# The last attention layer of a four-layer tower as a pipeline: attention of one chunk in pieces between the next chunk's projections

### What is the reference?

```python
def _rope(t, cos, sin):
    t = t.reshape(*t.shape[:-1], 2, D // 2)
    t1, t2 = (t[..., 0, :], t[..., 1, :])
    return jnp.concatenate([t1 * cos - t2 * sin, t1 * sin + t2 * cos], axis=-1)
xq = (x @ wq + bq).reshape(B, S, H, D)
xk = (x @ wk + bk).reshape(B, S, KV, D)
xv = (x @ wv + bv).reshape(B, S, KV, D)
q = _rope(xq, cos, sin)
k = jnp.repeat(_rope(xk, cos, sin), REP, axis=2)
v = jnp.repeat(xv, REP, axis=2)
scores = jnp.einsum('bqhd,bkhd->bhqk', q, k) / jnp.sqrt(jnp.float32(D))
probs = jax.nn.softmax(scores.astype(jnp.float32), axis=-1)
out = jnp.einsum('bhqk,bkhd->bqhd', probs, v).reshape(B, S, E)
...
h = h + _L3_attn_ref(_layernorm(h, axis=-1), L3_attn_wq, L3_attn_bq, L3_attn_wk, L3_attn_bk, L3_attn_wv, L3_attn_bv)
```

### Which lines change?

The layer's stage becomes a pipeline. The first chunk's projections run alone; then the attention of each chunk is cut into pieces (10 iterations of 6 places, as the values of a group follow two iterations behind its scores), and the next chunk's projections, cut into quarters of a tile (6 matmuls), rotations, the two layer-norm means and the turning of the values, are dealt out over these places on all engines by a table of assumed costs. The last chunk's attention runs alone. To hold two chunks at once, inputs, queries, keys and values have two buffers each. The projections now use one bank of PSUM (four before), the rotations, means and turned values share one, and the transposed probabilities use one (two before). A rotation is now two multiplications on GpSimd (by cosine and by sine) and two fp32 matmuls on TensorE that add up in PSUM (identity and permutation); ScalarE takes the high part from there and VectorE the low part.

```diff
--- before.py
+++ after.py
@@ -1804,26 +1804,202 @@
         for dst, name, n, per in ((w_q, "q_w", D, 2), (w_k, "k_w", 256, KT), (w_v7, "v_w", 256, KT)):
             units += units_of(dst, T[name].rearrange("p (k n) -> p k n", k=KT), n, per)
...
+        NQ7, NR7, TAIL = 12, 10, 2
+        o = W_AT + KT * D + 2 * KT * 256
...
+        s7 = [words(s3_at + i * GH * S, QT, QT, S, rows=S) for i in range(3)]
+        g_ps, r_ps = PS[:, 7, 0:CT], PS[:, 0, 0:CT]
+        pt_ps, o_ps = PS[0:S, 5, 0:QT * S], PS[:, 6, 0:QT * S]
+        fill = []
+        for m in range(NQ7):
+            fill += [("gemm", m, i) for i in range(4)]
+            if 1 <= m <= NR7:
+                fill.append(("rope", m - 1, 0))
+            if m == 3:
+                fill.append(("mean", 0, 0))
+            if m == 7:
+                fill.append(("var", 0, 0))
+        fill += [("turn", 0, 0), ("turn", 1, 0)]
+        cost = dict(gemm=0.68, rope=0.9, mean=0.45, var=0.45, turn=0.85)
+        gaps = []
+        for i in range(GROUPS + TAIL):
+            tail = i >= TAIL
+            gaps += [0.75 if i < GROUPS else 0.0] + ([0.45, 0.75, 0.75, 0.75, 0.3] if tail else [0.0] * 5)
+        whole = sum(gaps) + sum(cost[x] for x, _, _ in fill)
+        sched, at, now = [], 0, 0.0
+        for j, piece in enumerate(gaps):
+            now += piece
+            here = []
+            while at < len(fill) and (now < whole * (j + 1) / len(gaps) or j == len(gaps) - 1):
+                here.append(fill[at])
+                now += cost[fill[at][0]]
+                at += 1
+            sched.append(here)
+        assert at == len(fill)
+
+
...
+        def r_free(pe, what, m, d):
+
+            who, k = r_before[what, m]
+            if who == "rope":
+                pe.wait_ge(QV.sem, QV.at(f"lo{k}", d))
+            elif who == "mean":
+                pe.wait_ge(LV.sem, LV.at("center", d))
+            elif who == "var":
+                pe.wait_ge(LV.sem, LV.at("n1", d))
+            elif (what, m) == ("rope", 0):
+                round_before(pe, QA, f"vt{k}", d)
+            else:
+                pe.wait_ge(QA.sem, QA.at(f"vt{k}", d))
+
+        def project_p(pe, d, p, what, m, i):
+
+            if what == "gemm":
+                w, f = (w_q, m) if m < KT else (w_k, m - KT) if m < NR7 else (w_v7, m - NR7)
+                if i == 0:
+                    if m == 0:
+                        pe.wait_ge(SX.sem, SX.prev("lo", d))
+                        round_before(pe, QA, f"ev{NQ7 - 1}", d)
+                    else:
+                        pe.wait_ge(QA.sem, QA.at(f"ev{m - 1}", d))
+                for k in (2 * i, 2 * i + 1):
+                    for w_part, x_part in ((0, 0), (0, 1), (1, 0)):
+                        mm = pe.matmul(g_ps, w[:, k, w_part, f * P:f * P + P], xs[p][:, x_part, k, :],
+                                       start=k == 0 and w_part + x_part == 0, stop=k == KT - 1 and w_part == 1)
+                if i == 3:
+                    mm.then_inc(QP.done(f"gemm{m}"), 1)
+            elif what == "rope":
+                r_free(pe, what, m, d)
+                pe.wait_ge(QG.sem, QG.at(f"sin{m}", d))
+                pe.matmul(r_ps, ident, tcos[m % 2], start=True, stop=False)
+                pe.matmul(r_ps, const("rotate"), tsin[m % 2], start=False, stop=True).then_inc(QP.done(f"rope{m}"), 1)
+            elif what == "turn":
+                r_free(pe, what, m, d)
+                pe.wait_ge(QA.sem, QA.at(f"ev{NQ7 - 1}", d))
+                for b in (2 * m, 2 * m + 1):
+                    for f in range(2):
+                        col = b % 2 * 256 + f * P
+                        mm = pe.transpose(PS[0:S, 0, col:col + P], vT7[:, f, b * S:(b + 1) * S], ident)
+                mm.then_inc(QP.done(f"turn{m}"), 1)
+            elif what == "mean":
+                LP.here = 0
+                r_free(pe, what, m, d)
+                pe.wait_ge(LV.sem, LV.at("sum", d))
+                pe.matmul(r_ps, mean_w, s1, start=True, stop=True).then_inc(LP.done("mean"), 1)
+            else:
+                r_free(pe, what, m, d)
+                pe.wait_ge(LV.sem, LV.at("sumsq", d))
+                pe.matmul(r_ps, mean_w, s2, start=True, stop=True).then_inc(LP.done("var"), 1)
+
...
+
+            if what == "gemm" and i == 3:
+                a.wait_ge(QP.sem, QP.at(f"gemm{m}", d))
+                if m < NR7:
+                    if m >= 2:
+                        a.wait_ge(QG.sem, QG.at(f"sin{m - 2}", d))
+                    else:
+                        round_before(a, QG, f"sin{NR7 - 2 + m}", d)
+                    dst, b = raw[m % 2], bias("q_b", m) if m < KT else bias("k_b", m - KT)
+                else:
+                    round_before(a, QP, "turn1", d)
+                    dst, b = vT7[:, m - NR7, :], bias("v_b", m - NR7)
+                a.activation(dst, g_ps, ACT.Identity, bias=b).then_inc(QA.done(f"ev{m}"), 1)
+            elif what == "rope":
+                a.wait_ge(QP.sem, QP.at(f"rope{m}", d))
+                dst = qs7[p][:, m] if m < KT else ks7[p][:, m - KT]
+                a.activation(dst[:, 0], r_ps, ACT.Copy).then_inc(QA.done(f"hi{m}"), 1)
+            elif what == "turn":
+                a.wait_ge(QP.sem, QP.at(f"turn{m}", d))
+                a.activation(v7[p][:, 2 * m:2 * m + 2, :].rearrange("p b w -> p (b w)"), PS[0:S, 0, :], ACT.Copy
+                             ).then_inc(QA.done(f"vt{m}"), 1)
+            elif what == "mean":
+                ln_a1(a, d, sq2)
+            elif what == "var":
+                ln_a2(a, d, r_ps)
+
+        def project_g(g, d, what, m, i):
+            if what == "gemm" and i == 3 and m < NR7:
+                g.wait_ge(QA.sem, QA.at(f"ev{m}", d))
+                if m >= 2:
+                    g.wait_ge(QP.sem, QP.at(f"rope{m - 2}", d))
+                else:
+                    round_before(g, QP, f"rope{NR7 - 2 + m}", d)
+                for x, dst in (("cos", tcos), ("sin", tsin)):
+                    g.tensor_tensor(dst[m % 2].rearrange("p (b s) -> p b s", b=CB),
+                                    raw[m % 2].rearrange("p (b s) -> p b s", b=CB),
+                                    const(f"{x}_q" if m < KT else f"{x}_k").unsqueeze(1).broadcast_to([P, CB, S]), ALU.mult
+                                    ).then_inc(QG.done(f"{x}{m}"), 1)
+
+        def project_v(v, d, p, nxt, what, m, i):
+
+            if what == "rope":
+                v.wait_ge(QA.sem, QA.at(f"hi{m}", d))
+                dst = qs7[p][:, m] if m < KT else ks7[p][:, m - KT]
+                v.tensor_tensor(dst[:, 1], r_ps, dst[:, 0], ALU.subtract).then_inc(QV.done(f"lo{m}"), 1)
+            elif what == "mean":
+                ln_v2(v, d, nxt, r_ps)
+            elif what == "var":
+                ln_v4(v, d, r_ps)
+                ln_v5(v, d)
+                split_xn(v, d, d, 1 - p)
...
-                with v.Fori(0, NC) as c:
+                ln_v1(v, 0, h_chunk(1))
+                for what, m, i in fill:
+                    project_v(v, 0, 0, h_chunk(1), what, m, i)
+                    if (what, m) == ("rope", 3):
+                        ln_v3(v, 0, sq2)
+
+                def attend(c, slot, nxt):
                     V.here = 0
...
+                    if nxt is not None:
+                        QV.here = 0
+                    for i in range(GROUPS + 3):
+                        if i >= 3:
+                            g = i - 3
+                            dst = h_chunk(c)[:, g % 2 * 4:g % 2 * 4 + 4, g // 2 * S:(g // 2 + 1) * S]
+                            v.wait_ge(PE.sem, PE.at(f"O{g}_3", c))
+                            v.tensor_tensor(dst, o_ps.rearrange("p (j t) -> p j t", j=4), dst, ALU.add
+                                            ).then_inc(V.done(f"ctx{g}"), 1)
+                        if 0 < i <= GROUPS:
+                            g = i - 1
+                            v.wait_ge(AC.sem, AC.at(f"exp{g}", c))
+                            v.tensor_reduce(sum7[g % 3], s7[g % 3], AX.X, ALU.add).then_inc(V.done(f"sum{g}"), 1)
+                            own(v, V, c)
+                            v.reciprocal(sum7[g % 3], sum7[g % 3]).then_inc(V.done(f"rcp{g}"), 1)
+                        if i < GROUPS:
+                            v.wait_ge(PE.sem, PE.at(f"S{i}", c))
+                            v.tensor_reduce(mx7[i % 3], s_ps, AX.X, ALU.max).then_inc(V.done(f"max{i}"), 1)
+                            own(v, V, c)
+                            if i >= 3:
+                                v.wait_ge(PE.sem, PE.at(f"P{i - 3}_3", c))
+                            v.tensor_tensor(s7[i % 3], s_ps, heads16(mx7[i % 3]), ALU.subtract
+                                            ).then_inc(V.done(f"mask{i}"), 1)
+                        if nxt is not None and i < GROUPS + TAIL:
+                            if i == 0:
+                                ln_v1(v, c + 1, nxt)
+                            for here in sched[6 * i:6 * i + 6]:
```

(192 more changed lines are left out.)

### What did one profiled run look like?

How to read it: one execution, slowest core, us unless ns; L and a number is a source line. 1 busy time by engine, 2 the same in 40 slices (tenths; PEclk the granted TensorE clock), 3 DMA queues, 4 the chain that set the end, 5 groups by cost and what they waited for, 6 DMA issues and landing times. The chain is left out here.

```text
span 5272.8 us, 86374 instructions
## 1 busy us (share of the span) xinstructions
PE 4048.3 (77%) x34114; PEld 3194.6 (61%) x34114; DVE 3496.2 (66%) x3473; ACT 1407.8 (27%) x2605; POOL 1276.5 (24%) x678
## 2 busy tenths in 40 slices
PE   0378888889879966666676766677978888886888
PEld 0267766677667756655444444444767777775777
DVE  8764545644546667756899999996666655664444
ACT  1432222222231112211544444442022222222000
POOL 2322223322320000000555555551002212120000
PEclk9778777888778976567899999998996667766999
DMA  0410000000020000000100000001010000001000
GB/s 24 169 40 26 26 18 9 26 26 26 23 108 1 0 0 0 0 9 8 62 33 33 33 33 33 33 0 70 0 48 2 2 1 1 1 1 69 25 16 24
DMA packets 18173, 139.57 MB, mean 26 GB/s; under 512 B 3772, under 2 KB 4424, under 8 KB 6504
## 3 DMA queue, kind: packets, MB, share of 16 engines
q1 hardware_dynamic: 17896, 135.48, 6.6%
HBM read 109.65 MB, written 24.76 MB: 25 GB/s over the span
## 5 line engine op out<-in xcount | busy, mean ns | idle before, releaser
L325 PE MATMUL banks<-arena 128*128 128x260 bf16 x4864 | 1361.5, 280 | 169.4 <-DVE arena L379 102.0
L326 PE MATMUL banks<-arena 128*128 128x260 bf16 x4864 | 1352.2, 278 | 0.0
L327 PE MATMUL banks<-arena 128*128 128x260 bf16 x4864 | 1351.3, 278 | 0.0
L1541 POOL TENSOR_TENSOR arena<-arena 128x1040 f32<-128x1040 f32 x256 | 629.1, 2458 | 742.5 <-DVE arena L1574 396.7
L1639 PE MATMUL banks<-arena 128*128 128x260 f32 x2048 | 561.4, 422 | 229.8 <-DVE arena L1574 228.9
L325 PEld LDWEIGHTS banks<-arena 128*128 128x128 bf16 x4864 | 477.0, 98 | 290.3 <-issue 155.5
L1639 PEld LDWEIGHTS banks<-arena 128*128 128x128 f32 x2048 | 400.9, 205 | 388.5 <-DVE arena L1574 324.8
L1562 DVE TENSOR_TENSOR_SCAN arena<-banks,arena 128x1040 f32<-128x1040 f32 x256 | 591.8, 2312 | 8.5 <-issue 5.3
L326 PEld LDWEIGHTS banks<-arena 128*128 128x128 bf16 x4864 | 483.8, 99 | 110.7 <-issue 0.6
L327 PEld LDWEIGHTS banks<-arena 128*128 128x128 bf16 x4864 | 476.2, 98 | 84.2
L1602 ACT ACTIVATE banks<-arena 128x256 f32<-128x256 f32 x1024 | 426.1, 463 | 377.6 <-DVE arena L1562 377.5
(11 more groups left out here) (233 smaller groups left out, 5457.3 us busy)
## 6 DMA issues: line engine op xcount, KB each, us to landing
arena<-bc_scratch SPq DMA_DIRECT2D x8, 4160.0 KB, 13.7
arena<-h_scratch SPq DMA_DIRECT2D x16, 1040.0 KB, 5.0
arena<-in_qkv_w SPq DMA_DIRECT2D x12, 1024.0 KB, 4.9
h_scratch<-arena SPq DMA_DIRECT2D x1, 8320.0 KB, 22.3
out_h<-arena SPq DMA_DIRECT2D x8, 1040.0 KB, 3.9
arena<-in_base_w SPq DMA_DIRECT2D x8, 1024.0 KB, 8.0
h_scratch<-arena SPq DMA_DIRECT2D x7, 1040.0 KB, 4.6
arena<-h_scratch SPq DMA_DIRECT2D x1, 7280.0 KB, 21.0
```

Source lines behind the costliest of these rows:

```text
L325: pe.matmul(out, w_of(k, 0), x_of(k, 0), start=first and k == 0, stop=False)
L326: pe.matmul(out, w_of(k, 0), x_of(k, 1), start=False, stop=False)
L327: mm = pe.matmul(out, w_of(k, 1), x_of(k, 0), start=False, stop=last and k == kts - 1)
L1541: g.tensor_tensor(st[i % ST], ux[:, m, :].unsqueeze(1).broadcast_to([P, UN, CT]), words(BC_AT + slot * BC_W + q * UW, UN, CT), ALU.mult).t ...
```

### What were the times without the change?

| | |
|---|---|
| time, median of 3 runs | 5264.68 us (5260.61 to 5268.53) |
| the profiled execution | 5274.56 us, span 5272.8 us |
| TensorE matmul busy (PE) | 4048.3 us, 77% of the span |
| TensorE weight load busy (PEld) | 3194.6 us, 61% |
| VectorE busy (DVE) | 3496.2 us, 66% |
| ScalarE busy (ACT) | 1407.8 us, 27% |
| GpSimd busy (POOL) | 1276.5 us, 24% |

### What did the forecast say?

TensorE was taken to bound both projections and attention. First projections 50, seven mixed chunks 630 and last attention 72 give 752 us against 893 before, 141 less: 5125 us, range 5030 to 5225.

### Faster or slower?

Slower: a run takes 1.3% more time than it did.

The changed kernel took 5331.82 us (5321.20 to 5345.40, four runs) against 5266.21 us (5260.61 to 5268.53) of the one before: a ratio of 1.0128, with a 95% interval of 1.0103 to 1.0152. It is some 66 us slower, where 141 us less was forecast, and it lies outside the range.

A forecast was written before the change was run, and what follows sets the result against it.

The forecast's parts named there:

- I expect the mix to keep it too: Mixed chunks of the last attention layer: TensorE keeps clock 1.00 (2.4 GHz), as in the state-space stage; attention alone had 0.50.
- 74 us of TensorE's work at the full clock: Each mixed chunk at 2.4 GHz: 40 us projections, 6 us added rotation matmuls, 28 us attention (half of 56.2).
- 16 us of waits: Each mixed chunk: about 2 us for each of 8 groups, for softmax operations ahead of ScalarE's copies and for single banks.
- The seven mixed chunks: Attention of one chunk with the next chunk's projections: seven at 90 us, 630 us together.
- The first projections alone: Start of the stage, the first chunk's projections before any attention: 50 us.
- The rotations: A second fp32 matmul in each rotation: 10 more records of about 300 ns cost TensorE about 6 us a chunk.
- VectorE's relief: In the rotations, VectorE (DVE) loses three of its four operations per rotation; no time was put on it.
- the 2 us a group: Allowance in each of a chunk's 8 groups for softmax operations ahead of ScalarE's copies and for single banks; 16 us in all.
- The way to the other side: Mixed chunks: many 65-column matmuls hold the clock at 0.50, about 148 us a chunk, 5530 us; slower given 0.11.

### Why was the prediction wrong?

**The main cause.** The changed kernel is 66 us slower because pieces of the next chunk's layer norm were put in line, on ScalarE and VectorE, ahead of small operations for which TensorE waits. Once in every mixed chunk ScalarE waited for 6.5 us at the square of the centred chunk, with the copy of finished transposes behind it, and TensorE was idle for 6.6 us; later VectorE's 3.8 us sum of squares held back a residual add, and TensorE by up to 2.4 us. Behind the gaps TensorE's clock was at 1.2 GHz for stretches of 9 to 12 us and more, and over the mixed chunks it was at a mean of 0.80 of 2.4 GHz. With these two pieces alone moved to other places the same work took 5209.6 us instead of 5331.8, 59 us less than the kernel before and inside the range that was forecast, at a mean clock of 0.91. A mixed chunk lost 17.5 us by it: 7.6 of idle time and 9.9 of busy time, for the same matmuls.

**The step that failed** is "I expect the mix to keep it too": that one chunk's attention with the next chunk's projections between its pieces runs at TensorE's full clock. It rested on 5 us of another stage, where TensorE was busy for 2.22 us and still had 1.00. The waits in that stretch were 1.54 us long. The next two windows of the same stage, still of the kernel before, show what a longer one does:

```profile
3110.00:3115.00 5.00, 0.12 (x1) 0.12 (x1) 4.97 (x4) 0.46 (x2) 0.00 (x0) 0.85 0.00 0
3115.00:3120.00 5.00, 4.96 (x11) 2.96 (x12) 4.97 (x4) 2.84 (x8) 2.64 (x2) 0.50 0.00 0
```

```profile
3114.88 1.24 PE L1636 MATMUL banks<-arena 128*128 128x260 f32 x2 [6.12 <-DVE arena L1571]
```

What the step missed is that the mix had such gaps. With the gap of 6.6 us filled by 54 unneeded dense matmuls, the wait itself left in place, the same mix ran on at 1.00 for some 15 us, the busy time of the needed matmuls fell by 10 us a chunk, and the kernel took 43 us less. The step was also too strong for the mix without long gaps: with the two pieces moved, and no wait over 2.3 us but two at the first scores of a chunk, the mean clock was 0.91 and not 1.00.

A mixed chunk was put at 74 us of TensorE's work at the full clock and 16 us of waits, 90 us. It took 116.8 us: 98.3 busy and 18.5 idle. That the idle time came out near 16 is partly luck: 6.6 us of it are one wait that the sum did not have. What the waits do to the clock was not in the sum. At a mean clock of 0.80, 98.3 us of busy time are an estimated 98.3 x 0.80 = 79 us at the full clock (with the two pieces moved, 88.4 x 0.91 = 80), so some 19 us a chunk went to the low clock, and 5 to work that was put too low. The sum halved the attention's 56.2 us of matmul time for the full clock; eight products took 1.07 us at 0.50 and 0.65 at 1.00, and 48 scores 0.93 and 0.68, which is less than a halving. The seven mixed chunks took 700.65 + 106.9 = 808 us instead of 630, 178 of the 207 us between 5125 and 5332. The first projections alone were a second term too low: 70.8 us instead of 50. Some 11.5 of these pass before the first matmul, as in the kernel before.

The Trainium skill, in "TensorE: Matmul & The Clock Gate", section "HAM oscillation — how this bites in real kernels", tells of a kernel whose bursts of matmuls wait between them, so that the engine drops to its low clock in each wait and starts each burst cold. The trace agrees, with other numbers: 1.00 before the gap of 6.6 us, 0.50 for 12 us behind it. There the waits are for a DMA; here they are for an instruction of ScalarE that stands in the wrong place. The same page of the Trainium skill says, in "Architectural detail: the array is 16× 32×32, not 1× 128×128", that ScalarE and VectorE take their instructions strictly in order. The trace agrees: ScalarE sat idle for 6.51 us before the square while a copy that was ready stood behind it.

**The rotations** were put at 6 us a chunk more. Their records were busy for (126.6 - 48.1) / 8 = 9.8 us a chunk more, part of it at the low clock. Leaving out the identity matmul gave back 3.9 us a chunk, 23 us in all, so this term was right in order of size and is about a third of the 66 us, not the main cause. VectorE's relief was real (its busy time fell from 403.7 to 322.9 us in six chunks); what it was worth was not tried, and VectorE was not what bound the chunk (busy for 403.7 of 669.6 us before).

**The price of the rest of the change** (single banks, two buffers, second rotation matmul, new order within the parts) was forecast as 6 us for the rotations and a part of the 2 us a group. With all projections put behind the attention again, and the rest kept, a chunk took 132.1 us against 111.6 before: 20.5 us a chunk (7.5 busy, 13 idle) before any interleaving. Of the busy part 7.2 us are the rotations' second matmul. Interleaving as made gave back 15 us of the 20.5, and with the layer norm's pieces moved 33 us. So the net was 111.6 + 20.5 - 15.3 = 116.8 as made, and 111.6 + 20.5 - 32.8 = 99.3 with the two pieces moved. Which of the single banks, the buffers and the order makes how much of the 13 idle us was not tried apart. The waits in that kernel show 7.9 us a chunk of transposes waiting for ScalarE's copies (47.1 us in six) and 3.3 of rotations waiting for VectorE (20.0 us); the kernel before has no such waits.

**The way to the other side** was named as short matmuls that hold the clock at 0.50 in the mix, giving 5530 us. That was not it: the clock was 0.80 as made, and 0.91 with two instructions moved. But it was not wholly wrong either, as the mix stayed at 0.50 for 12 us once the clock had dropped.

**What stays open.** With the two pieces moved the chunk, at 99.3 us and a clock of 0.91, is still above the 90 us that were forecast. TensorE is busy for 88.4 us of it, an estimated 8 of them lost to the low clock, though no other wait than the two at the first scores of a chunk is longer than 2.3 us; which waits bring the drops about was not tried. Of the 10.9 us idle, 42.0 / 6 = 7 are waits for ScalarE's copies and 2 (11.8 us in six chunks) are two gaps of some 6 us that the profile puts down to no engine, at the first scores of a chunk; that the jump back of the loop makes them is a guess that was not tried. How much of the 122 us the move of the square gave and how much that of the sum of squares was not tried apart, and that the second, shorter gap lowers the clock by itself is not shown.

### What carries over to other kernels?

When one engine's stream is interleaved with another task, check each helper engine's order for a long operation whose input comes late and that stands ahead of a short one which the bound engine waits for; put it where its input is already there. In forecasts for TensorE, price a gap twice, as idle time and as the low clock of the work behind it: filling one gap of 6.6 us with useless matmuls made this kernel 6 us a chunk faster. A change that brings several things at once (fewer banks, another order, interleaving) needs each of them priced: here the parts without the interleaving cost 20 us a chunk. And read the windows on both sides of the row that a clock forecast rests on: here the next ones showed the drop.

### What did the runs show of the hardware?

Being busy did not bring the clock back at once: behind the gap TensorE was busy for 11.63 of 12 us with transposes, products and some projections, at 0.50, while the same mix stayed at 1.00 for some 15 us when the gap was filled with dense matmuls. So the mix ran at either level, by what came before it.

A long gap is not the only thing that goes before a drop. In the changed kernel the clock fell from 1.00 to 0.50 at about 4156 us with no wait over 0.91 us in the 22 us before; TensorE had been busy for 7.43 of 9 us with the mix.
